# Swapping the halves of keys and queries by DMA instead of by a matmul, in an eight-core transformer kernel

## The diff under test

The permutation matmul `zs` and its matrix are gone. SyncE's queue copies each normalized chunk (fp16) within SBUF with its 32-row halves swapped, in four transfers of 32 partitions, into a new tile ZS of two buffers. `ro` of a chunk comes later in the list: chunk c-4 ahead of the normalization of chunk c-2, and chunks 6 and 7 after the units u = 1 and 2 of attention have begun. The sine product is made in place in ZS instead of from pO into RBT.

```diff
 def qkv_pieces(n):
     out = []
-    for c in range(DJ + 3):
-        if 2 <= c < DJ + 2:
+    for c in range(DJ + 2):
+        if 4 <= c:
+            out.append(("ro", n, c - 4))
+        if 2 <= c:
             out.append(("zn", n, c - 2))
         if c < DJ:
             out.append(("qk", n, c))
-        if c >= 3:
-            out.append(("zs", n, c - 3))
         if 1 <= c <= DJ:
             out.append(("ss", n, c - 1))
         if c % 2 == 1 and c < DJ:
             out.append(("v", n, c // 2))
-        if c >= 3:
-            out.append(("ro", n, c - 3))
...
 def attn_pieces(n, fill=(), norm=(), then=()):
...
                 out.append(("ot", n, (u - 2) // 4))
+        if 1 <= u <= 2:
+            out.append(("ro", n, 5 + u))
         first.some(out, "dve", 3)
...
     def pe(self, e):
...
-            elif k == "zs":
-                _, n, c = p
-                e.wait_ge(S["zn"], 8 * n + c + 1)
-                if n_ro:
-                    e.wait_ge(S["rot_b"], n_ro)
-                if c == 0 and n_ot:
-                    e.wait_ge(S["o_sb"], n_ot)
-                e.matmul(self.pO[:], self.SW[:], self.zbuf(self.ZN, c),
-                         start=True, stop=True).then_inc(S["filled"], 1)
...
-                    e.wait_ge(S["rot_b"], n_ro)
...
     def dve(self, e):
...
                 if m >= 2:
                     e.wait_ge(S["roped"], m - 1)
+                    e.wait_ge(S[f"zs_in{m % 2}"], 64 * (m // 2))
...
-                e.wait_ge(S["filled"], F["zs", n, c])
-                if m:
-                    e.wait_ge(S["roped"], m)
-                e.tensor_tensor(self.RBT[:], self.pO[:], self.TAB[:, o:o + BT],
+                e.wait_ge(S[f"zs_in{m % 2}"], 64 * (m // 2 + 1))
+                zs = self.zbuf(self.ZS, c)
+                e.tensor_tensor(zs, zs, self.TAB[:, o:o + BT],
                                 op=OP.mult).then_inc(S["rot_b"], 1)
...
-                e.tensor_tensor(dst, self.zbuf(self.RA, c), self.RBT[:], op=OP.add).then_inc(S["roped"], 1)
+                e.tensor_tensor(dst, self.zbuf(self.RA, c), zs, op=OP.add).then_inc(S["roped"], 1)
...
     def sp(self, e):
...
+            elif k == "zn":
+                _, n, c = p
+                m = 8 * n + c
+                e.wait_ge(S["zn"], m + 1)
+                if m >= 2:
+                    e.wait_ge(S["roped"], m - 1)
+                zn, zs = self.zbuf(self.ZN, c), self.zbuf(self.ZS, c)
+                for q in range(4):
+                    e.dma_start(out=zs[32 * q:32 * q + 32, :],
+                                in_=zn[32 * (q ^ 1):32 * (q ^ 1) + 32, :]).then_inc(S[f"zs_in{m % 2}"], 16)
```

More of the change, by code:

```diff
@@ L46 @@
     "x1_st0", "x1_st1", "x1_st2", "x1_st3",
-    "z_sq", "ss_ln", "rn", "zn", "rot_a", "rot_b", "roped", "v_sb",
+    "z_sq", "ss_ln", "rn", "zn", "zs_in0", "zs_in1", "rot_a", "rot_b", "roped", "v_sb",
     "s_min", "p_exp", "den", "p_norm", "pt_a", "pt_b", "o_sb", "x2",
@@ L342, in _number @@
                 self.RB[p[:3] if k == "w2" else p[1:] if k in ("a0", "a0h") else p] = r
-            if k in ("a0", "lst", "qk", "ss", "zs", "v", "sc", "tp", "av", "wo", "w1") \
+            if k in ("a0", "lst", "qk", "ss", "v", "sc", "tp", "av", "wo", "w1") \
                     or (k == "w2" and p[3] == NPC - 1):
@@ L395, in _declare_dram @@
         self.dbd = inp("bd", [128, 128], BF16)
-        self.dsw = inp("sw", [128, 128], FP16)
         self.dout = nc.dram_tensor("outT", [D, T], F32, kind="ExternalOutput").ap()
@@ L417, in _alloc @@
         self.RA = self.sb("RA", 2 * BT, FP16)
-        self.RBT = self.sb("RBT", BT, FP16)
+        self.ZS = self.sb("ZS", 2 * BT, FP16)
         self.P = self.sb("P", 2 * 1280)
@@ L457, in _alloc @@
         self.EYE = self.sb("EYE", 128)
-        self.SW = self.sb("SW", 128, FP16)
         ps = self.st.enter_context(self.nc.psum_tensor("pR", [128, 3 * 512], F32))
@@ L519, in pe @@
         halved = None
-        n_sc = n_zn = n_ss = n_ro = n_ln = n_ot = 0
+        n_sc = n_zn = n_ss = n_ln = n_ot = 0
         for p in self.order:
@@ L557, in pe @@
                 if j == 0:
-                    e.wait_ge(S["const_in"], 80)
+                    e.wait_ge(S["const_in"], 64)
                     if n_sc:
@@ L619, in pe @@
                 n_ss += 1
-            elif k == "ro":
-                n_ro += 1
-            elif k == "zs":
-                _, n, c = p
-                e.wait_ge(S["zn"], 8 * n + c + 1)
-                if n_ro:
-                    e.wait_ge(S["rot_b"], n_ro)
-                if c == 0 and n_ot:
-                    e.wait_ge(S["o_sb"], n_ot)
-                e.matmul(self.pO[:], self.SW[:], self.zbuf(self.ZN, c),
-                         start=True, stop=True).then_inc(S["filled"], 1)
+            elif k == "zn":
                 n_zn += 1
@@ L1274, in sp @@
         e.dma_start(out=self.EYE[:], in_=self.deye).then_inc(S["const_in"], 16)
-        e.dma_start(out=self.SW[:], in_=self.dsw).then_inc(S["const_in"], 16)
         e.dma_start(out=self.MASK[:], in_=self.dmask).then_inc(S["const_in"], 16)
@@ L1326, in make_consts @@
     c["bd"] = (a[:, None] // 64 == a[None, :] // 64).astype(np.float32).astype(BB)
-    swap = (a // 64) * 64 + (a % 64 + 32) % 64
-    c["sw"] = (a[:, None] == swap[None, :]).astype(np.float16)
     half = np.arange(0, DH, 2, dtype=np.float64)
```

## The program it belongs to

```python
q = l2norm(q) * qs
k = l2norm(k) * ksc
# rotary_xpos
q = q * cos * scale + rotate_half(q) * sin * scale
k = k * cos / scale + rotate_half(k) * sin / scale
# rotate_half: x1, x2 = split(x, 2); concatenate([-x2, x1])   (64 elements per head)
o = local_attention(q, k, v)            # windows of 512, one window back
```

## The kernel as it stood

| | |
|---|---|
| time, median of 3 runs | 1864.33 us |
| profiled execution: time, span | 1865.05 us, 1863.5 us |
| spans of the 8 cores | 1854.7 to 1863.5 us |
| TensorE (PE) matmul busy | 1698.6 us, 91% |
| VectorE (DVE) busy | 1035.8 us, 56% |
| ScalarE (ACT) busy | 783.5 us, 42% |
| chain that ended last | PE 70%, DVE 14%, issue 7%, ACT 6%, DMA 1% |
| software queue (weights) | 157.30 MB, 50.1% of 16 DMA engines |
| hardware queue (tables, x1, output) | 21.26 MB, 3.4% |

### One profiled run, no edit

One profiled execution on the slowest core, in us unless ns is written; L12 is line 12 of the kernel. 1 busy time (PEld: TensorE's weight loads), 2 busy tenths in 40 slices (PEclk: granted clock), 3 DMA queues, 4 the chain that ended last, 5 costly groups with the idle time before them and its releaser, 6 DMA issues.

```text
span 1863.5 us, 31744 instructions; the slowest of 8 cores (1854.7 to 1863.5 us)
## 1 busy us (share of the span) xinstructions
PE 1698.6 (91%) x9980; PEld 781.3 (42%) x9980; DVE 1035.8 (56%) x1947; ACT 783.5 (42%) x1445; POOL 170.0 (9%) x243
## 2 busy tenths in 40 slices
PE   6988888799998999899989998999899989999995
PEld 2433333344444444444434444444444434443442
DVE  1455575696367734782466347734772668373243
ACT  2445554475345514452344245524553346331211
POOL 3320110111000000000000000000000000001000
PEclk9999899899999999999999999999999999999998
DMA  9930000331663475657736754575346824779992
GB/s 153 167 60 24 12 1 23 80 60 33 105 115 61 86 128 95 111 107 127 125 64 125 121 88 89 95 127 93 88 83 123 163 48 75 125 137 172 157 169 61
DMA packets 40174, 180.58 MB, mean 97 GB/s; under 512 B 4176, under 2 KB 12624, under 8 KB 27344
## 3 DMA queue, kind: packets, MB, share of 16 engines
q0 software_dynamic: 28656, 157.30, 50.1%
q1 hardware_dynamic: 11360, 21.26, 3.4%
HBM read 323.25 MB, written 12.58 MB: 180 GB/s over the span
## 4 chain that ended last, share of the span: by engine, by line
PE 70%; DVE 14%; issue 7%; ACT 6%; DMA 1%; DVEq 1%; ACTq 0%; POOL 0%; POOLq 0%
PE pR L737 31%; PE pR L754 11%; PE pR L547 9%; PE pS L605 6%; DVE NM L1079 4%; ACT P L875 3%; PE pR L723 3%; PE pR L636 3%; PE pR L688 2%; DVE P L1093 2%; DVE PT L1101 1%; PE pS L676 1%; DVE XT L1158 1%; DVE X L938 1%; DMA WA<-wa 1%
## 5 line engine op out<-in xcount | busy, mean ns | idle before, releaser
L737 PE MATMUL pR<-HN,WA 128*128 128x512 bf16 (+1 forms) x2752 | 613.4, 380 | 7.9 <-DVE XT L1116 7.0
L737 PEld LDWEIGHTS pR<-HN,WA 128*128 128x128 bf16 (+1 forms) x2752 | 270.5, 99 | 333.5 <-issue 16.4
L754 PE MATMUL pR<-WA 128*128 128x512 bf16 (+1 forms) x1408 | 382.5, 384 | 0.0
L900 ACT ACTIVATE GT<-pR,VEC 128x512 bf16<-128x512 f32 (+1 forms) x176 | 120.9, 687 | 464.1 <-PE pR L737 464.0
L1143 DVE SCALAR_TENSOR_TENSOR WA<-pR,VEC,GT 128x512 bf16<-128x512 f32 (+1 forms) x176 | 132.0, 750 | 297.5 <-PE pR L737 275.9
L547 PE MATMUL pR<-XT,WA 128*128 128x512 bf16 x1024 | 254.0, 399 | 29.4 <-DMA XT<-xT 16.7
L875 ACT ACTIVATE P<-pS,NM 128x640 bf16<-128x640 f32 (+4 forms) x256 | 183.8, 723 | 186.2 <-DVE NM L1079 138.2
L754 PEld LDWEIGHTS pR<-WA 128*128 128x128 bf16 (+1 forms) x1408 | 121.2, 98 | 161.7 <-issue 47.5
L1079 DVE TENSOR_REDUCE NM<-pS 128x1 f32<-128x640 f32 (+4 forms) x256 | 177.1, 733 | 16.8 <-PE pS L676 16.6
L547 PEld LDWEIGHTS pR<-XT,WA 128*128 128x128 bf16 x1024 | 97.6, 101 | 155.0 <-issue 57.6
L688 PE MATMUL pR<-EYE,P 128*128 128x128 bf16 x1120 | 104.8, 220 | 33.1 <-DVE PT L1101 21.6
(11 more groups left out here) (95 smaller groups left out, 1620.7 us busy)
## 6 DMA issues: line engine op xcount, KB each, us to landing
WA<-w_i POOLq DMA_DIRECT2D x80, 1024.0 KB, 8.4
WA<-w_i POOLq DMA_DIRECT2D x64, 704.0 KB, 7.7
outT<-SB SPq DMA_DIRECT2D x32, 256.0 KB, 6.9
WA<-wa POOLq DMA_DIRECT2D x7, 1024.0 KB, 49.8
WQKV<-wqkv_i POOLq DMA_DIRECT2D x6, 1024.0 KB, 49.2
WA<-w_i POOLq DMA_DIRECT2D x8, 768.0 KB, 8.4
TAB<-rope SPq DMA_DIRECT2D x8, 512.0 KB, 4.9
x1h<-XT SPq DMA_DIRECT2D x4, 1024.0 KB, 4.9
```

Source lines behind the costliest of these rows:

```text
L737: ins = e.matmul(bank[0:wd, :], self.slot(i)[:, w0 + 128 * j:w0 + 128 * j + wd], self.HN[:, BT * j:BT * (j + 1)], start=(j == 0), stop=(j ...
L754: ins = e.matmul(self.ring[r], self.slot(i)[0:kk, 128 * pc:128 * (pc + 1)], self.hg(pc)[0:kk, :], start=(pc == 0), stop=(pc == NPC - 1))
L900: e.activation(self.GT[0:wd, g0:g0 + BT], self.ring[self.RB[p]][lo:lo + wd, :], AF.Gelu, bias=self.vec(n // NB, O_B1G + c)[lo:lo + wd, :]) ...
```

## Forecast, written ahead of the run

TensorE was taken to set the pace in the chunks, with TensorE and VectorE both nearly full in attention. 14 + 20 - 13 = 21 us off gave 1843 us; forecast 1844 us, 8 times in 10 between 1830 and 1859.

## On the chip

Change in run time: +2.0%.

The changed kernel takes 1901.49 us (median of 4 runs, 1899.73 to 1905.15) against 1864.59 us: 36.9 us slower, ratio 1.0197, 95% interval 1.0178 to 1.0216. The profiled execution has a span of 1898.2 us.

What follows compares the result with a forecast made beforehand.

Steps and rivals of the forecast that it cites:

- 14 + 20 - 13: Whole kernel: 14 us of removed swap matmuls plus 20 us of removed waits, less 13 us for rotations in attention.
- 8 us from a chunk's normalization to its rotation: Among the chunks: a rotation follows its normalization by two chunks of about 4 us each, so transfers have 8 us.
- a table of 512 KB that lands in 4.9 us: Transfers: since this table lands in 4.9 us, 32 KB pieces should do no worse, even with four issues in a row.
- the prediction's named way to the other side: Transfers queue behind weight loads; VectorE stalls 2 us in most of 48 rotations; about 1880 us; chance of slower 0.09.
- TensorE's 14 us: On TensorE: 64 swap matmuls removed at 0.22 us each, so 14 us saved.
- the 20 us of waiting: TensorE idles 23.9 us ahead of swaps until VectorE has read bank pO; some 20 us of that goes.
- the 34 us: On TensorE: the savings of 14 us from removed swaps and 20 us from removed waits, taken together.
- that last wait needed "anyhow": What remains of 23.9 us idle after some 20 go becomes a wait for the last normalization, which attention needs anyhow.
- 13 us for sixteen rotations: In attention: two rotations a step, about 1 us each, give back up to 16 us; part fits into pauses, so 13.
- not 21: Whole kernel: the net saving the prediction summed to, 21 us, giving 1843 us.
- VectorE's sine product: Among the chunks: reading fp16 from SBUF instead of fp32 from PSUM, as the cosine product (425 ns against 688); off the path.

## Afterwards

### Why the prediction was wrong

The forecast was 1844 us (1830 to 1859), faster with a chance of 0.86; the kernel took 1901.49 us against 1864.59.

**The main cause, which no term of the sum held: PSUM banks,** the buffers into which TensorE writes and which VectorE or ScalarE then reads. The change takes ten entries out of a step's list of chunks, and the matmuls of the feed-forward's second product are woven by share between those entries. Before, two of these products ended right ahead of a product of values for attention, which took the bank just closed and left the other bank to the next product. Now they end earlier, the next product comes before the product of values, and the rule that gives out the banks puts it into the very bank that VectorE has yet to empty; a third product in attention meets the same. VectorE's add, which empties the bank, stands behind a normalization or a rotation. TensorE waits 48.3 us so, three times a step in six steps, and runs part of what follows at 1.2 GHz. With only the next product's bank changed the kernel took 1871.91 us, 29.6 us less; with only the old places restored, by empty entries, 1876.53 us, 25.0 us less. The step of the prediction that failed is its sum, "14 + 20 - 13" (removed matmuls and removed waits, less the rotations in attention): it priced what the removed matmuls cost and took for granted that the work around them keeps its place and its banks.

**The transfers.** The prediction gave them 8 us from a chunk's normalization to its rotation, and concluded from a table of 512 KB that lands in 4.9 us that they would fit. Both were too favourable. In the list rotations 0 to 5 stand between the same normalizations as before the change, one normalization earlier than the prediction had them; only 6 and 7 moved. In step 7 of the kernel with banks and loads mended, the sine product could have begun 3.6 to 6.3 us after its chunk's normalization, not 8. The transfers fit, nearly, where no load is ahead: the median landed in 1.9 us, and VectorE waited 9.0 us in all. Close behind a weight load one took 8.2 us, and beside the load of the second layer's WQKV 17.8 us. Transfers behind weight loads were the prediction's named way to the other side, with VectorE stalling in most rotations; but a wait stands behind about three transfers a step, not behind most. Leaving the transfers out saved 9.6 us as the kernel was changed and 18.9 us with the banks mended; some 7.5 of these lie in step 3's attention alone (66.4 us with the transfers, 58.9 without), where the three loads of WQKV run. Starting the loads after the last rotation, with the transfers kept and the banks mended, saved 21.3 us and brought 1850.59 us; how much of that is the moved loads' own no run separates. The two causes together, banks and loads, are worth 1901.49 - 1850.59 = 50.9 us, more than the loss.

**TensorE's 14 us and the 20 us of waiting.** With both causes removed the stretch from the first key product to the first score is 219.9 us over steps 2 to 7, against 239.5: 19.6 us saved. That is 48 swap matmuls of 0.22 us (10.6), the waits ahead of swaps in these steps (2.4 a step, 14.2 of the 23.9), and less waiting of the products of values (13.0 to 6.6 us), less 11.7 us in which attention's first mask matmul waits for the last normalization. Steps 0 and 1 gain about 2 us more there. So the 34 us were too much: the prediction had that last wait needed "anyhow" and kept only 4 us for it.

**Rotations in attention.** 13 us for sixteen rotations were set against the gain, which is 9.8 for the twelve of steps 2 to 7; those six attentions grew from 330.6 to 339.2 us, 8.6 us, once banks and loads were out of the way. No run moves the rotations alone, but the growth is of the size forecast. In sum the change, so mended, is worth about 14 us (1864.62 to 1850.59, ratio 0.993, 0.9908 to 0.9951), not 21.

**VectorE's sine product** fell from 688 to 420 ns as forecast from the cosine product's 425, and off the path it changed nothing that shows.

### What to carry to other kernels

Where buffers or banks are given out by order in a list, removing an entry is a change of everything woven into that list: print who gets which bank, before and after, and look for a product that reopens the bank just closed. A small transfer on the path is priced by what is queued when it starts, not by its landing alone: look at which loads start in the stretch, and move those that have time. A gain forecast from removed work should name the wait that comes up next: here it took back 12 of the 25 us that swaps and the waits ahead of them had cost in six steps.

### What the runs showed of the hardware

- A 32 KB transfer within SBUF from SyncE's queue lands in 1.9 us in the median, and an issue takes 0.575 us in the median. Behind loads from GpSimd's queue it took about as long as the loads: 8.2 us where loads of 704 KB took 9.2, and 17.8 us where loads of 1 MB took 17.5. Another queue did not bring it past them.
- The Trainium skill, "DMA: Bandwidth & Descriptors", section "Issuing engines are not separate DMA queues", says that transfers run on the same 16 DMA engines and interleave, whichever engine started them. The trace agrees as to the sharing, with 8.2 us behind a load against 1.9 us; how the two interleave no run here shows.
- A pause of 3.24 us on TensorE, in a stretch that had other pauses, was soon followed by matmuls at 0.43 us each in place of 0.22 us; the mean granted clock of 1544.9 to 1549.5 us was 0.64. From the first key product of a step to its first score (steps 2 to 7) it was 0.96 after the change, 0.98 to 1.00 before it, and 1.00 with banks and loads mended.
